# Moving weight splits, context products and gate parts, and shortening the last walk, in an alignment and mixture-of-experts kernel

### Which function is being tuned?

```python
x = x + jnp.tanh(g_xattn[0]) * align(ctx_1024, _layernorm(x))   # align: below, per batch
x = x + jnp.tanh(g_ffn[0]) * ffn(_layernorm(x), ...)

def align(small, large):
    D = _pairwise_euclidean(small, large)          # 128 x 128
    R = _dtw_cost(D)                               # r = d_ij + min(up, left, diag)
    i_idx, j_idx, valid = _backtrack(R, T1, T2)    # the path from the last corner to the first
    return zeros.at[j_idx].add(small[i_idx] * valid)

def ffn(X, ...):                                   # 8 experts, the best 2, and a shared one
    shared = silu(X @ sW1 + sb1) @ sW2 + sb2
    activation = sqrt(softplus(X @ routing_W.T + expert_bias))
    combine = ...                                  # (token, expert) gates, zero but for the best 2
    hdn = silu(einsum('nd,edh->enh', Xf, rW1) + rb1)
    y = einsum('enh,ehd->end', hdn, rW2) + rb2
    return shared + einsum('ne,end->nd', combine, y)
```

### What does the change do?

- In the order of TensorE and ScalarE, the rests and low parts of w1 come ahead of the squares of w2 (with their sums at pair 20, not 7); the context products come six pairs later.
- The second walk has three steps, not four: the first row of a group takes its end from the last row of the next, by one more column block in place_row. The first comparison reads the spans from PSUM.
- One of the four calls of the filler matmul ahead of the mask products goes. A call is one float32 matmul, which the profile shows as two instructions.
- In the tail, hidden(5) comes ahead of second(0), the square roots ahead of low_halves(0), and the parts of the gates go from VectorE to GpSimd; normalised(3) and (4) come behind the gates. The bias products open the accumulation of the shared expert in pairs.

```diff
--- before.py
+++ after.py
@@ -131,7 +131,7 @@
         gather = sb("gather", [P, 2, QB, 2 * P - LANES], F16)
         spread = sb("spread", [P, 2, NG, P], F16)
         owner = sb("owner", [P, 2, NG])
-        place_row = sb("place_row", [P, GROUP, P], F16)
+        place_row = sb("place_row", [P, GROUP + 1, P], F16)
         batch = sb("batch", [P, B])
 
         st = sb("st", [P, B, 6])
@@ -172,7 +172,7 @@
         U = sb("U", [P, NG + 1])
         own_u = sb("own_u", [P, NG, LANES], F16)
         V = sb("V", [P, GROUP + 1])
-        VB = sb("VB", [P, GROUP + 1, B], F16)
+        VB = sb("VB", [P, GROUP, B], F16)
         junk = sb("junk", [P, S])
         span = sb("span", [P, 2, B])
         below = d2
@@ -199,6 +199,7 @@
         usum = sb("usum", [P, B, E])
         uerr = sb("uerr", [P, B, E])
         res = sb("res", [P, B, E])
+        res2 = sb("res2", [P, B, E])
         cf = sb("cf", [P, B, NB], BF16)
         cfb = cf[:, :, 0:6 * E].rearrange("p k (b e) -> p k b e", e=E)
         cfT = sb("cfT", [NB, TOK], BF16)
@@ -246,7 +247,7 @@
             "low_r", "mask_r", "al", "x1_r", "st2_r", "mv2_r", "ve2", "rs2"))
         lg_ps, lg_r, spa, above_r, chain, sort_r, pw, rt, cfT_ps, cfT_r = (sem(n) for n in (
             "lg_ps", "lg_r", "spa", "above_r", "chain", "sort_r", "pw", "rt", "cfT_ps", "cfT_r"))
-        h_ps, h_r, hs_r, hi2_r, hl_r, y_r, acc_r, o_out = (sem(n) for n in ("h_ps", "h_r", "hs_r", "hi2_r", "hl_r", "y_r", "acc_r", "o_out"))
+        parts_r, h_ps, h_r, hs_r, hi2_r, hl_r, y_r, acc_r, o_out = (sem(n) for n in ("parts_r", "h_ps", "h_r", "hs_r", "hi2_r", "hl_r", "y_r", "acc_r", "o_out"))
 
         block = ctx.enter_context(nc.Block())
 
@@ -345,7 +346,7 @@
                 sync.dma_start(o_v[:, k, :], xt[:, k, :]).then_inc(o_out, 16)
             sync.wait_ge(o_out, 16 * B)
         READY = 7
-        SELECT = 6
+        SELECT = 7
         LANE = 14
         B_LOADS = 9
 
@@ -464,7 +465,6 @@
 
             pool.wait_ge(code_r, 2)
             low(jumps[:, 2:GROUP, 1:S], code[:, 2:GROUP, 1:S], code[:, 2:GROUP, 0:S - 1]).then_inc(jumps_r, 1)
-            jump(0)
 
 
             for k, part in enumerate(HALVES):
@@ -482,11 +482,23 @@
                 pool.wait_ge(hs_r, s + 1)
                 low(halves[:, s % 3, 1, :], hsc[:, s % HSC, :], halves[:, s % 3, 0, :]).then_inc(hl_r, 1)
 
-            low_halves(0)
             pool.wait_ge(sort_r, B)
             nc.gpsimd.tensor_tensor(root[:, :, :], sorted_sp[:, :, 0:2].rearrange("p k a -> p a k"), half[:, 0:2 * B].rearrange("p (a k) -> p a k", a=2),
                                     ALU.pow).then_inc(pw, 1)
-            for s in range(1, NE):
+            low_halves(0)
+            pool.wait_ge(rt, 2)
+            low_halves(1)
+            low_halves(2)
+            nc.gpsimd.tensor_copy(cfb[:, :, 2:5, :], gate[:, :, :].unsqueeze(2).to_broadcast([P, B, 3, E])).then_inc(parts_r, 1)
+            pool.wait_ge(parts_r, 1)
+            nc.gpsimd.tensor_tensor(res[:, :, :], gate[:, :, :], cfb[:, :, 2, :], ALU.subtract).then_inc(parts_r, 1)
+            pool.wait_ge(parts_r, 2)
+            nc.gpsimd.tensor_copy(cfb[:, :, 1:6:4, :], res[:, :, :].unsqueeze(2).to_broadcast([P, B, 2, E])).then_inc(parts_r, 1)
+            pool.wait_ge(parts_r, 3)
+            nc.gpsimd.tensor_tensor(res2[:, :, :], res[:, :, :], cfb[:, :, 1, :], ALU.subtract).then_inc(parts_r, 1)
+            pool.wait_ge(parts_r, 4)
+            nc.gpsimd.tensor_copy(cfb[:, :, 0, :], res2[:, :, :]).then_inc(parts_r, 1)
+            for s in range(3, NE):
                 low_halves(s)
 
         @block.scalar
@@ -663,13 +675,13 @@
             first_weights_high()
             turned_weights()
             spreads(0)
+            for n in range(KT * (NE // TRIO)):
+                first_weights_low(n)
             for k in range(2):
                 second_squares(k)
             small_squares()
             all_squares()
             spreads(1)
-            for n in range(KT * (NE // TRIO)):
-                first_weights_low(n)
             identities()
             means()
             for h in range(2):
@@ -841,7 +853,7 @@
             mm.then_inc(psum0_r, 1)
 
             def other_squares():
-                pe.wait_ge(d2_r, 1)
+                pe.wait_ge(w1l_r, KT * (NE // TRIO))
                 pe.wait_ge(wsum_r, 5)
                 for k in range(2):
                     mm = nc.tensor.matmul(pSum, ones[:, :], wpart[:, k, 1:4], start=(k == 0), stop=(k == 1))
@@ -855,7 +867,7 @@
                 i, trio = n // (NE // TRIO), n % (NE // TRIO)
                 pe.wait_ge(idw_r, 1)
                 pe.wait_ge(rwF_r, 2)
-                pe.wait_ge(wsum_r, 6)
+                pe.wait_ge(d2_r, 1)
                 pe.wait_ge(sel_r, SELECT)
                 if i:
                     pe.wait_ge(w1l_r, trio + 1)
@@ -907,16 +919,16 @@
                     turn_weights()
                 if n in (4, 5):
                     stretched_tokens(n - 4)
-                if n == 7:
-                    other_squares()
                 if 8 <= n < 8 + KT * (NE // TRIO):
                     first_weights(n - 8)
-                if n in (16, 17):
-                    context_scaled(n - 16)
-                if n in (18, 19):
-                    context_rest(n - 18)
-                if n in (21, 22):
-                    centred_copy(n - 21)
+                if n == 20:
+                    other_squares()
+                if n in (22, 23):
+                    context_scaled(n - 22)
+                if n in (25, 26):
+                    context_rest(n - 25)
+                if n in (28, 29):
+                    centred_copy(n - 28)
 
 
             pe.wait_ge(centl_r, 2)
@@ -947,10 +959,13 @@
             pe.wait_ge(v_r, 1)
             raise_clock(3, bank[5][:, 128:256])
             pe.wait_ge(vb_r, 1)
-            for r in range(GROUP):
-                mm = nc.tensor.matmul(pSpan, place_row[:, r, :], VB[:, r:r + 2, :], start=(r == 0), stop=(r == GROUP - 1))
-            mm.then_inc(span_ps, 1)
-            raise_clock(4, bank[5][:, 128:256])
+            for r in range(1, GROUP):
+                nc.tensor.matmul(pSpan, place_row[:, r, :], VB[:, r - 1:r + 1, :], start=(r == 1), stop=False, skip_group_check=True)
+            nc.tensor.matmul(pSpan[:, B:2 * B], place_row[:, 0, :], VB[:, 0, :], start=False, stop=False, skip_group_check=True)
+
+            nc.tensor.matmul(pSpan[:, 0:B], place_row[:, GROUP, :], VB[:, GROUP - 1, :], start=False, stop=True,
+                             skip_group_check=True).then_inc(span_ps, 1)
+            raise_clock(3, bank[5][:, 128:256])
 
             pe.wait_ge(span_r, 1)
             pe.wait_ge(tok_ps, KT)
@@ -1013,6 +1028,7 @@
             hidden(2)
             hidden(3)
             hidden(4)
+            hidden(HOLD)
             pe.wait_ge(w2l_r, 2)
 
             def second(s):
@@ -1032,26 +1048,27 @@
                             pe.wait_ge(lg_r, 1)
                         else:
                             pe.wait_ge(acc_r, 2 * (n - 3) + 2)
+                        if s == SHARED:
+                            for j in (k, k + 1):
+                                nc.tensor.matmul(pY[s][j], cfT[:, S * j:S * j + S], bias[:, :], start=(j == k), stop=False,
+                                                 skip_group_check=True)
                     for a, b in ((0, 0), (0, 1), (1, 0)):
                         mm = nc.tensor.matmul(pY[s][k], halves[:, s % 3, a, S * k:S * k + S], w2[:, b, expert[s], :],
-                                              start=(k % 2 == 0 and (a, b) == (0, 0)),
-                                              stop=(s != SHARED and a == 1), skip_group_check=True)
-                    if s == SHARED:
-                        mm = nc.tensor.matmul(pY[s][k], cfT[:, S * k:S * k + S], bias[:, :], start=False, stop=True,
-                                              skip_group_check=True)
+                                              start=(s != SHARED and k % 2 == 0 and (a, b) == (0, 0)),
+                                              stop=(a == 1), skip_group_check=True)
                     mm.then_inc(y_r, 1)
 
 
             for s in range(NE):
                 second(s)
                 if s == 2:
-                    pe.wait_ge(rt, 5)
+                    pe.wait_ge(parts_r, 5)
                     pe.wait_ge(pre_r, 5)
                     for k in range(B):
                         mm = nc.tensor.transpose(pC[:, S * k:S * k + S], cf[:, k, :], identb[:, :])
                     mm.then_inc(cfT_ps, 1)
-                if s + HOLD < NE:
-                    hidden(s + HOLD)
+                if s + HOLD + 1 < NE:
+                    hidden(s + HOLD + 1)
 
         @block.vector
         def _(dve):
@@ -1143,6 +1160,8 @@
             home = place_row[:, 0, 0:1]
             nc.vector.tensor_copy(bass.AP(home.tensor, home.offset, [list(home.ap[0]), [P + 1, GROUP], [GROUP, 2 * NG]]),
```

(35 more changed lines are left out.)

### What did one profiled run look like?

The page is one execution under the profiler, slowest core; times in us unless marked ns, Lnnn a source line. Parts: engine busy times, 40 slices in busy tenths (PEclk is TensorE's granted clock), DMA queues, the critical chain, the costliest instruction groups (busy, mean ns, idle before and its releaser), DMA issues.

```text
span 110.3 us, 2203 instructions; the slowest of 8 cores (106.7 to 110.3 us)
## 1 busy us (share of the span) xinstructions
PE 83.8 (76%) x582; PEld 61.8 (56%) x582; DVE 92.6 (84%) x566; ACT 64.0 (58%) x124; POOL 41.8 (38%) x84
## 2 busy tenths in 40 slices
PE   3799963249805999794993899598998975999960
PEld 3689963139704555451792897484644543556730
DVE  5448692999999999999959888659599999987992
ACT  0653759599085724579999100127399895796500
POOL 7467909830000970000350596002106747043700
PEclk9999995555595579999999589859999999999999
DMA  2969241707400000000000000000000000000005
GB/s 54 259 174 292 53 71 28 76 10 263 168 3 3 0 0 3 0 0 6 0 3 1 6 2 6 0 0 0 6 0 0 0 3 0 0 0 0 0 6 190
DMA packets 9280, 4.66 MB, mean 42 GB/s; under 512 B 4154, under 2 KB 9220, under 8 KB 9268
## 3 DMA queue, kind: packets, MB, share of 16 engines
q1 hardware_dynamic: 7716, 3.53, 12.7%
q10 hardware_dynamic: 1392, 0.85, 2.5%
q0 software_dynamic: 160, 0.14, 1.1%
HBM read 3.70 MB, written 0.79 MB: 41 GB/s over the span
## 4 chain that ended last, share of the span: by engine, by line
PE 47%; DVE 18%; DMA 13%; ACT 7%; issue 7%; SPq 5%; DVEq 1%; ACTq 0%
PE bank L984 10%; PE bank L1036 8%; DMA w2f<-L_ffn_rW 8%; PE bank L862 5%; DVE junk L1253 5%; PE bank L879 5%; DVE xt L1387 4%; PE bank L752 4%; DMA ct<-ctx 3%; PE bank L784 2%; SPq L309 2%; PE bank L897 2%; PE bank L887 2%; ACT centred L568 2%; DMA lane_rows<-dist 2%
## 5 line engine op out<-in xcount | busy, mean ns | idle before, releaser
L1181 DVE TENSOR_TENSOR_SCAN arena<-arena,Dall 128x33 f32<-128x33 f32 x70 | 15.5, 221 | 2.0 <-DMA Dall<-lane_rows 2.0
L412 POOL TENSOR_TENSOR Dall<-turned,Dall 128x512 f16<-128x512 f32 x9 | 10.4, 1158 | 15.4 <-ACT turned L725 15.4
L1036 PE MATMUL bank<-w,Dall 128*128 128x256 f16 x108 | 14.0, 273 | 2.6 <-DVE xt L1387 2.1
L752 PE MATMUL bank<-ident,ones 128*128 128x128 f32 x68 | 12.7, 334 | 3.4 <-POOL ones L360 1.8
L1171 DVE TENSOR_TENSOR arena<-arena 128x32 f32<-128x32 f32 x70 | 13.5, 193 | 0.0
L1036 PEld LDWEIGHTS bank<-w,Dall 128*128 128x128 f16 x108 | 9.7, 98 | 6.9 <-DVE xt L1387 2.8
L752 PEld LDWEIGHTS bank<-ident,ones 128*128 128x128 f32 x68 | 11.3, 240 | 3.8 <-POOL ones L360 1.8
L1387 DVE SCALAR_TENSOR_TENSOR xt<-bank,gout,xt 128x256 f32<-128x256 f32 x32 | 13.0, 475 | 0.1
L984 PE MATMUL bank<-xT,w 128*128 128x512 f16 x54 | 12.7, 380 | 0.3 <-ACT xT L520 0.3
L879 PE MATMUL bank<-DF,gather 128*128 128x128 f16 x64 | 10.5, 240 | 2.2 <-DVE LF L1158 2.2
L879 PE MATMUL bank<-LF,gather 128*128 128x128 f16 x64 | 10.7, 243 | 0.0
(11 more groups left out here) (263 smaller groups left out, 207.9 us busy)
## 6 DMA issues: line engine op xcount, KB each, us to landing
w1f<-L_ffn_rW SPq DMA_DIRECT2D x2, 512.0 KB, 7.1
w2f<-L_ffn_rW SPq DMA_DIRECT2D x1, 1024.0 KB, 8.4
xt<-x SPq DMA_DIRECT2D x4, 128.0 KB, 4.5
ct<-ctx ACTq DMA_DIRECT2D x4, 128.0 KB, 4.8
out<-xt SPq DMA_DIRECT2D x2, 128.0 KB, 1.8
out<-xt ACTq DMA_DIRECT2D x2, 128.0 KB, 1.8
lane_rows<-dist SPq DMA_DIRECT2D x3, 64.0 KB, 1.8
w1f<-L_ffn_sW SPq DMA_DIRECT2D x1, 128.0 KB, 5.6
```

The lines of the kernel that those rows point to most:

```text
L412: return nc.gpsimd.tensor_tensor(o, whole, high, ALU.subtract)
L752: nc.tensor.matmul(o, ones[:, :], ident[:, :], start=True, stop=True)
L1036: mm = nc.tensor.matmul(pY[s][k], halves[:, s % 3, a, S * k:S * k + S], w2[:, b, expert[s], :], start=(k % 2 == 0 and (a, b) == (0, 0)), s ...
L1181: nc.vector.tensor_tensor_scan(R[:, t + 1, :], M[:, t, :], Dall[:, t, :], BIG, ALU.min, ALU.add).then_inc(costs, 1)
```

### What were the times without the change?

| what | value |
|---|---|
| time, median of 3 runs | 111.15 us (111.15 to 112.29) |
| the profiled execution's own time | 112.14 us |
| its span, slowest core (core 7) | 110.3 us |
| spans of the eight cores | 106.7 to 110.3 us |
| granted clock of TensorE, core 7 | 0.876 of full speed |
| busy, core 7: TensorE, VectorE, ScalarE, GpSimd | 83.8, 92.6, 64.0, 41.8 us |
| the last flag products end, flags are read | 56.5 us, 56.57 us |
| the mask of batch 0 is done, its first product | 72.04 us, about 72.9 us |
| the last gated addition ends | about 108.1 us |

### What was expected?

Three stretches on VectorE or behind it set the end: dynamic programme -1.1 us, walk -0.46, -0.47 and -0.1 us, tail -1.9 us. The sum of -4.0 us was taken as -3.7 us, giving 107.4 us, range 105.9 to 109.4 us.

### Did it help?

Change in run time: -4.4%.

The changed kernel takes 106.40 us (median of 10 runs, 106.21 to 107.12) against 111.43 us before (10 runs, 110.98 to 113.34). The ratio is 0.9555, with a 95% interval of 0.9518 to 0.9593: about 5.0 us faster. The main part of it is the tail, from the first hidden product to the last gated addition, which is 3.37 us shorter on every core. The spans of the eight cores are now 103.8 to 104.5 us in the profiled execution and lie closer together than the 106.7 to 110.3 us of before.

The account below looks back on a forecast made before the run.

Parts of the forecast that it names:

- the tail: Gated additions to the end: gate parts move from VectorE to GpSimd, TensorE gets hidden(5) early; about -1.9 us.
- the first stretch: End of the dynamic programme: VectorE's 1.2 us wait for TensorE should shrink, about -1.1 us.
- the filler: Walk, ahead of the mask products: one of four fillers goes, eight matmuls in 1.87 us, about -0.47 us.
- hidden(5) ahead: Tail: TensorE gets hidden(5) early; no size of its own within the tail's -1.9 us.
- the paired bias products: Shared expert in the tail: pairing should spare some of VectorE's waits; no size of its own.
- The fear that ScalarE would take something back: Tail: ScalarE, nearly as loaded, may take back some of the gain; no size of its own.
- The backlog: TensorE's lateness after standing 4.4 us at the sums of squares; w1's rests fill that, gone by the last pair.
- the strongest way to end slower: TensorE at half clock through w1's rests, context products queued at last pair, GpSimd's parts delaying shared expert; slower: 0.05.
- One step less: Second walk: one step of 0.46 us goes.
- the term of 0.1 us for the comparison straight from PSUM: Rest of the walk: comparison straight from PSUM, less a fifth small product, about -0.1 us.
- the sum of 4.0 us: All three stretches together: -4.0 us, taken as -3.7 us for later low parts on GpSimd and the clock.

### Why the prediction came near, and which steps missed

The prediction was 107.4 us, with 105.9 to 109.4 us as the range; 106.40 us was measured. The gain was forecast as 3.7 us and measured as 5.0 us. The direction and the range held, but the sum came near partly by luck: the tail was sized far too small, and the first stretch and the filler too large.

**The tail is the main cause, and it was sized at 1.9 us for 3.4 us.** With the whole old tail put back the kernel took 109.79 us instead of 106.40 us. The forecast took the 1.9 us that VectorE spent on the bfloat16 parts of the gates, called VectorE busy to the end behind them, and booked these 1.9 us as the gain. Putting these parts alone back on VectorE costs 0.62 us in the tail (29.59 against 28.97 us). The larger shares are of order:

| put back, one after the other, at full clock | tail, us | step |
|---|---|---|
| nothing | 28.97 | |
| hidden(5) behind second(0) | 30.10 | +1.13 |
| and the gate parts on VectorE | 30.69 | +0.59 |
| and the old order around the gates | 32.05 | +1.36 |
| and single bias products (the whole old tail) | 32.34 | +0.29 |

hidden(5) ahead keeps VectorE from waiting for TensorE at the hidden products and the shared expert. In the old tail VectorE was not busy to the end but waited 1.13 us for TensorE, and 0.30 us in the new one. The forecast named this move, and the paired bias products, and gave neither a price of its own. It did not name the order around the gates at all. This order starts the gated additions 0.44 us earlier (12.00 us after the first hidden product, not 12.44 us), and it takes VectorE's parts, where they are still on VectorE, out of reach of GpSimd's subtraction. About 0.9 us of the old 1.9 us was not work, as the rows of the old kernel show:

```profile
90.75 1.16 POOL L412 TENSOR_TENSOR Dall<-turned,Dall 128x512 f16<-128x512 f32 x1 [1.48 <-ACT turned L725]
90.88 1.08 DVE L1395 CAST cf<-res 128x64 bf16<-128x64 f32 x1
```

The cast of 64 elements took 1.08 to 1.12 us beside the subtraction and 0.21 us without it. These 0.9 us and the 0.44 us make up the 1.36 us of the order; what the order is worth with the parts on GpSimd, as in the changed kernel, no kernel shows at full clock. The fear that ScalarE would take something back did not come true.

**The first stretch was sized at 1.1 us for 0.45 us, by the wrong mechanism on most cores.** The forecast took VectorE's wait of 1.2 us for TensorE at the flags, which was that of core 7, and said that the backlog should be gone by the last pair. On core 7 the gain was 1.08 us, as forecast. On the other seven VectorE had no such wait before the change, and on the median core the stretch went from 37.34 to 36.89 us for another reason. Two subtractions of GpSimd for the bias b2 had each held up one short operation of VectorE (0.19 us became 0.56 us, 0.22 us became 0.70 us); in the new order the second comes at the flags or behind them. With the old order of weights and context products back it came ahead of them again, the stretch took 0.41 us more, and VectorE again waited for TensorE on core 7 alone. The backlog itself was not gone everywhere: on two cores of the changed kernel VectorE still waits 0.9 and 0.8 us, where ScalarE's squares came late. The later context products took 2.05 us a pair and not 1.10 us, on all eight cores, at a clock that had fallen to 0.50 (1.2 GHz); on core 2 TensorE had been busy for only 0.57 us of the 2 us ahead of the fall. The forecast had named later context products at a low clock as part of the strongest way to end slower; they came, and six cores had room for them.

**The walk was right in its step and wrong in its filler.** One step less was sized at 0.46 us and measured 0.47 us (2.12 to 1.65 us) on the median core. The filler was sized at 0.47 us from core 7, whose clock was low there. On six cores of eight the mask, not the filler, ended last: the stretch from VB to the hidden products shrank by only 0.11 us, which is the term of 0.1 us for the comparison straight from PSUM, and with the fourth filler alone put back it stayed at 3.79 us. On the two cores at 0.50 it shrank by 1.45 us. With the old walk and its filler back the kernel took 0.97 us more, and two cores again showed the low clock and 5.24 us.

So the sum of 4.0 us would be, on a usual core, 0.45 + 0.47 + 0.11 + 3.37 = 4.4 us. Of the other 0.6 us about 0.4 us fits the low clock of the walk, since the old walk put back costs 0.97 us where its stretches on a usual core grow by 0.58 us; how the remainder divides is not shown. Taking each part of the change back in the timed kernels gives 3.39 + 0.97 + 0.29 = 4.65 us, with an uncertainty of some tenths in each, as the changed kernel was not timed beside them.

### What carries over to other kernels?

Work taken off a full engine is worth what the next engine lets through: price the order of the feeding engine and the overlap with its neighbours in the same sum, not only the removed instructions. Before an operation's time is booked as work, compare it with the same operation elsewhere in the trace; one that takes several times as long and ends together with another engine's is waiting. An order of one engine can also gain by moving another engine's operations off the path, so look at what really went before the gain is put down to the wait that was aimed at. Read a wait on all cores before it goes into a sum, since the slowest core shows costs (here a low clock) that the others do not have.

### What did the runs show of the hardware?

**VectorE held by GpSimd.** VectorE's cast from float32 in SBUF to bfloat16, 128x64, took 1.08 and 1.12 us when it started inside a GpSimd subtraction of 128x512 with two SBUF inputs, and 0.21 us otherwise; it ended within 0.1 us of the subtraction's end each time. A GpSimd subtraction of only 9x256 (0.66 us) did the same to VectorE's short operations with two SBUF inputs in the dynamic programme, 0.56 us for 0.19 us and 0.70 us for 0.22 us. Operations that read one operand from PSUM were not lengthened: the gated additions took 1.65 us for four beside the subtraction of 128x512 and without it, and the reading of the flags 0.68 us beside the one of 9x256. By the Trainium skill's page "GPSIMD Engine Reference", section "1. Specifications", GpSimd shares its SBUF interfaces with VectorE, with contention for VectorE's instructions in a two-port mode or with two SBUF inputs. This case's traces agree for the operations with two SBUF inputs; no row tells in which port mode the cast ran. Even the changed kernel has one such case, a 128x32 subtraction of 1.04 us in the gates where its like take 0.19 us.

**A third granted clock.** Beside 0.50 and 1.0, the records show 0.81 in the tail of the kernels with the fourth filler alone, with the old order around the gates and with hidden(5) back, after TensorE had been busy without a pause at full clock; six 512-column matmuls then took 1.75 us and not 1.46 us. With the fourth filler it came to cores 0 to 3 within one window of 2 us and to cores 4 to 7 in another; with hidden(5) back it came only to cores 0 to 3, to cores 2 and 3 in the window from 88 to 90 us and to cores 0 and 1 in that from 92 to 94 us. The Trainium skill's page "TensorE: Matmul & The Clock Gate", section "Seeing it yourself", tells of a peak-current limiter that takes a whole die to 13/16 of the clock once three of its cores run dense matmuls. The value agrees, and so does the run with the fourth filler in that each die fell together. The changed kernel does not agree: all eight of its cores ran the same tail, TensorE busy without a pause for 14 us (76 to 90 us), and its granted clock stayed at 1.0 up to 100 us. With hidden(5) back the four cores did not fall together either. What decides whether it comes in this kernel stays open.

**The low clock in the walk** came to two cores of eight before and with the old walk, where TensorE pauses 1.20 us ahead of the span products (1.13 us on one core), and to none in the profiled executions of the changed kernel and of the eight others with the short walk, where it pauses 0.66 to 0.74 us. The number of fillers behind the pause did not matter for it: with four of them and the short walk no core fell. The code is the same on all cores, so the same pause of 1.20 us is followed by a fall on some and not on others; why on these is not shown.
